# The patch product of a small vision tower: four-pass fp32 matmuls replaced by three fp32r products of high and low parts

### What does this kernel compute?

```python
# x: (32, 3, 112, 112) float32; 49 patches of 16 x 16 x 3 per image, 1568 tokens, D = 128
patches = images.reshape(B, C, NH, P, NH, P).transpose(0, 2, 4, 1, 3, 5).reshape(B, NPATCH, 768)
x = patches @ W_patch + b_patch + pos_embed            # the product that is changed
coords, spinor = x @ W_coord + b_coord, x @ W_spinor + b_spinor
K0 = jnp.sum(spinor * spinor, axis=-1)
x_enh = (coords @ W_embed + b_embed) * K0[..., None] + x
h = (layernorm(x_enh) * gamma + beta) @ W_out + b_out
h = h + attention(layernorm(h))                        # 8 heads, 49 tokens an image
h = h + experts(layernorm(h))                          # 2 shared and 64 routed experts, top 6
```

### Which lines change?

The weights and each of the 24 patch tiles (128x392) are written as a high part, rounded to fp32r by ScalarE, and a low part, the difference, by VectorE (tiles 0 to 3 of a chunk) and GpSimd (tiles 4 and 5). The parts live in buffers of the expert loop, as a ring of eight tiles; a tile is free once its three products are done. TensorE multiplies high by high, low weights by high tile, and high weights by low tile. ScalarE writes the high tiles of chunks 1 and 2 between its stage 1 of chunk 0 and that of chunk 1, the first half of chunk 3 right behind them, and the second half in the next wave, behind stage 1 of chunk 1 and stage 2 of chunk 0. VectorE writes its low tiles of chunks 1 and 2 ahead of embed(1), and those of chunk 3 ahead of embed(2).

```diff
--- before.py
+++ after.py
@@ -171,7 +171,9 @@
         woutT_mm, woutT_ready, fold_mm, fold_ready = sem("woutT_mm"), sem("woutT_ready"), sem("fold_mm"), sem("fold_ready")
         bq1_ready, qbias_ready, band_ready = sem("bq1_ready"), sem("qbias_ready"), sem("band_ready")
         pads_ready, zeros_ready = sem("pads_ready"), sem("zeros_ready")
-        x0_mm, x0_ready = sem("x0_mm"), sem("x0_ready")
+        wpatch_high, wpatch_low, tile_high, tile_low, tile_low2, tile_mm = (
+            sem("wpatch_high"), sem("wpatch_low"), sem("tile_high"), sem("tile_low"), sem("tile_low2"), sem("tile_mm"))
+        x0_ready = sem("x0_ready")
         cs_mm, spinco_ready = sem("cs_mm"), sem("spinco_ready")
         man_mm, xman_ready, xmk_ready, xenh_ready = sem("man_mm"), sem("xman_ready"), sem("xmk_ready"), sem("xenh_ready")
 
@@ -225,6 +227,17 @@
         kflat = kT[:, :, :].rearrange("p a b -> p (a b)")
         qhead = qbuf[:, :, :, :].rearrange("p a b (i s) -> p (a b i s)", s=2 * SEQ).rearrange("p (i t s) -> p i t s", t=2, s=SEQ)
         chunk = [slice(c * CW, (c + 1) * CW) for c in range(CH)]
+
+        wph = wh[:, :, :].rearrange("p a b -> p (a b)")
+        wpl = wl[:, :, :].rearrange("p a b -> p (a b)")
+        wpflat = wpatch[:, :, :].rearrange("p a b -> p (a b)")
+        RING = 2 * CH
+        DVE_TILES = 4
+
+        def tile_of(i, high):
+
+            a, b = (hidh, x2h) if high else (hidl, x2l)
+            return (a if i % RING < CH else b)[:, i % CH, :]
 
         def bcast(ap, axis, count):
             ap = ap.unsqueeze(axis)
@@ -343,17 +356,22 @@
 
         @block.tensor
         def _(pe):
-            pe.wait_ge(s_wpatch, 16)
+            pe.wait_ge(wpatch_low, 1)
 
             def patch_product(c):
-                pe.wait_ge(s_pat[c], 16)
                 if c == 3:
                     pe.wait_ge(fold_ready, 2)
                 for k in range(KT):
-                    if c == 0 and k == KT // 2:
-                        pe.wait_ge(s_pat_rest, 16)
-                    last = pe.matmul(bA[c][:, 0:CW], wpatch[:, k, :], pat[:, k, chunk[c]], start=(k == 0), stop=(k == KT - 1))
-                last.then_inc(x0_mm, 1)
+                    i, at = c * KT + k, slice(k * P, (k + 1) * P)
+                    pe.wait_ge(tile_high, i + 1)
+                    pe.matmul(bA[c][:, 0:CW], wph[:, at], tile_of(i, True), start=(k == 0), stop=False)
+                    pe.matmul(bA[c][:, 0:CW], wpl[:, at], tile_of(i, True), start=False, stop=False)
+                    if k < DVE_TILES:
+                        pe.wait_ge(tile_low, c * DVE_TILES + k + 1)
+                    else:
+                        pe.wait_ge(tile_low2, c * (KT - DVE_TILES) + k - DVE_TILES + 1)
+                    last = pe.matmul(bA[c][:, 0:CW], wph[:, at], tile_of(i, False), start=False, stop=(k == KT - 1))
+                    last.then_inc(tile_mm, 1)
 
             def folded_biases():
 
@@ -695,8 +713,33 @@
         def _(act):
 
             act.preload_act_table_set("natural_log_exp_and_others")
-            act.wait_ge(s_weights, 16)
-            act.wait_ge(s_consts, 16)
+            act.wait_ge(s_wpatch, 16)
+            act.activation(wph[:, :], wpflat[:, :], ACT.Copy).then_inc(wpatch_high, 1)
+
+            def high_tiles(c, first, count):
+
+                for k in range(first, first + count):
+                    i = c * KT + k
+                    if k == 0:
+                        act.wait_ge(s_pat[c], 16)
+                    if c == 0 and k == KT // 2:
+                        act.wait_ge(s_pat_rest, 16)
+                    if i >= RING:
+                        act.wait_ge(tile_mm, i - RING + 1)
+                    act.activation(tile_of(i, True), pat[:, k, chunk[c]], ACT.Copy).then_inc(tile_high, 1)
+
+            def split_patches(c):
+                if c == 0:
+                    high_tiles(0, 0, KT)
+                    act.wait_ge(s_weights, 16)
+                    act.wait_ge(s_consts, 16)
+                elif c == 1:
+                    high_tiles(1, 0, KT)
+                    high_tiles(2, 0, KT)
+                elif c == 2:
+                    high_tiles(3, 0, KT // 2)
+                else:
+                    high_tiles(3, KT // 2, KT // 2)
 
             def take_spinco(c):
                 act.wait_ge(cs_mm, c + 1)
@@ -743,7 +786,7 @@
                 squares(1, c)
                 take_h1(c)
 
-            stages = (None, take_spinco, take_manifold, lambda c: squares(0, c), lambda c: deviation(0, c), None, centred_h1,
+            stages = (split_patches, take_spinco, take_manifold, lambda c: squares(0, c), lambda c: deviation(0, c), None, centred_h1,
                       lambda c: deviation(1, c), None, take_q)
 
             def split_gate_up(p, hs, after=None):
@@ -931,6 +974,18 @@
 
         @block.vector
         def _(dve):
+            def low_tiles(c):
+
+                for k in range(DVE_TILES):
+                    i = c * KT + k
+                    dve.wait_ge(tile_high, i + 1)
+                    if i >= RING:
+                        dve.wait_ge(tile_mm, i - RING + 1)
+                    dve.tensor_tensor(tile_of(i, False), pat[:, k, chunk[c]], tile_of(i, True).bitcast(F32), ALU.subtract).then_inc(tile_low, 1)
+
+            dve.wait_ge(wpatch_high, 1)
+            dve.tensor_tensor(wpl[:, :], wpflat[:, :], wph[:, :].bitcast(F32), ALU.subtract).then_inc(wpatch_low, 1)
+            low_tiles(0)
             dve.wait_ge(s_weights, 16)
             dve.tensor_scalar(posb[:, :], w(W_POS, SEQ), w(V_PATCH, 1), None, ALU.add).then_inc(posb_ready, 1)
             dve.tensor_tensor(bq1[:, :], w(V_BQ, 1), w(V_OCR, 1), ALU.add).then_inc(bq1_ready, 1)
@@ -945,9 +1000,14 @@
 
             def embed(c):
 
+                if c == 1:
+                    low_tiles(1)
+                    low_tiles(2)
+                elif c == 2:
+                    low_tiles(3)
                 if c == 0:
                     dve.wait_ge(posb_ready, 1)
-                dve.wait_ge(x0_mm, c + 1)
+                dve.wait_ge(tile_mm, (c + 1) * KT)
                 dve.tensor_tensor(x0[:, c, :].rearrange("p (a b) -> p a b", a=CI), bA[c][:, 0:CW].rearrange("p (a b) -> p a b", a=CI),
                                   bcast(posb[:, :], 1, CI), ALU.add).then_inc(x0_ready, 1)
                 if c == 0:
@@ -1154,6 +1214,17 @@
             pool.memset(half[:, :], 1.0 / SHARED).then_inc(half_ready, 1)
             pool.memset(mhalf[:, :], -0.5).then_inc(mhalf_ready, 1)
 
+            def low_tiles():
+                for c in range(CH):
+                    for k in range(DVE_TILES, KT):
+                        i = c * KT + k
+                        pool.wait_ge(tile_high, i + 1)
+                        if i >= RING:
+                            pool.wait_ge(tile_mm, i - RING + 1)
+                        pool.tensor_tensor(tile_of(i, False), pat[:, k, chunk[c]], tile_of(i, True).bitcast(F32), ALU.subtract).then_inc(tile_low2, 1)
+
+            low_tiles()
+
             def square(n, c):
                 pool.wait_ge(rstd_ready[n], c + 1)
                 pool.tensor_tensor(rstd2[:, c, :], rstd[:, c, :], rstd[:, c, :], ALU.mult).then_inc(rstd2_ready[n], 1)
```

### Where does the old version spend its time?

The page is one execution under the profiler, slowest core; times in us unless marked ns, Lnnn a source line. Parts: engine busy times, 40 slices in busy tenths (PEclk is TensorE's granted clock), DMA queues, the critical chain, the costliest instruction groups (busy, mean ns, idle before and its releaser), DMA issues.

```text
span 349.4 us, 7135 instructions
## 1 busy us (share of the span) xinstructions
PE 332.1 (95%) x1955; PEld 283.0 (81%) x1955; DVE 227.0 (65%) x467; ACT 209.8 (60%) x490; POOL 258.0 (74%) x271
## 2 busy tenths in 40 slices
PE   3999998899999999999999999999999999999994
PEld 2553446677687888899999999999999999999992
DVE  0223898667876577766766766766766766766665
ACT  1116886767566455576676666666666666766762
POOL 1000355875846557899999999999999999999992
PEclk9999999999989589999999999999999999999998
DMA  8940000000020202996576566567566567556102
GB/s 294 383 122 2 0 1 1 24 24 3 0 60 2 58 23 47 239 237 166 122 165 168 122 172 163 119 170 163 124 169 164 124 153 178 127 159 173 34 0 94
DMA packets 15280, 39.77 MB, mean 114 GB/s; under 512 B 2072, under 2 KB 11040, under 8 KB 15264
## 3 DMA queue, kind: packets, MB, share of 16 engines
q1 hardware_dynamic: 15264, 39.58, 42.8%
HBM read 38.36 MB, written 1.20 MB: 113 GB/s over the span
## 4 chain that ended last, share of the span: by engine, by line
PE 78%; DVE 8%; ACT 4%; issue 3%; DMA 3%; POOL 2%; SPq 1%; POOLq 0%; DVEq 0%; ACTq 0%
PE bank L572 20%; PE bank L563 14%; PE bank L565 13%; PE bank L564 13%; PE bank L355 4%; DMA pat<-patches 3%; PE bank L434 2%; PE bank L473 1%; PE bank L518 1%; PE bank L454 1%; PE bank L534 1%; PE bank L425 1%; PE bank L443 1%; POOL hid L1234 1%; DVE ssum L1003 1%
## 5 line engine op out<-in xcount | busy, mean ns | idle before, releaser
L1234 POOL TENSOR_TENSOR hid<-prod,pat 128x392 f32<-128x392 f32 x128 | 144.4, 1148 | 13.9 <-DVE prod L1076 11.7
L1082 DVE TENSOR_TENSOR hidl<-hid,hidh 128x392 fp32r<-128x392 f32 x132 | 85.6, 649 | 66.5 <-PE bank L572 33.4
L854 ACT ACTIVATE hidh<-hid 128x392 fp32r<-128x392 f32 x132 | 69.8, 529 | 69.3 <-POOL hid L1234 69.1
L563 PE MATMUL bank<-x2h,wh 128*128 128x392 f32 x264 | 94.1, 356 | 0.0
L565 PE MATMUL bank<-x2h,wl 128*128 128x392 f32 x264 | 90.9, 344 | 0.0
L564 PE MATMUL bank<-x2l,wh 128*128 128x392 f32 x264 | 90.7, 344 | 0.0
L1076 DVE TENSOR_TENSOR prod<-bank,act_g 128x392 f32<-128x392 f32 x132 | 73.9, 561 | 2.9 <-ACT act_g L848 2.7
L848 ACT ACTIVATE act_g<-bank 128x392 f32<-128x392 f32 x132 | 64.4, 489 | 7.3 <-PE bank L565 6.0
L563 PEld LDWEIGHTS bank<-x2h,wh 128*128 128x128 f32 x264 | 50.1, 190 | 4.7 <-issue 0.7
L564 PEld LDWEIGHTS bank<-x2l,wh 128*128 128x128 f32 x264 | 50.4, 191 | 0.0
L565 PEld LDWEIGHTS bank<-x2h,wl 128*128 128x128 f32 x264 | 50.2, 190 | 0.0
(11 more groups left out here) (142 smaller groups left out, 415.4 us busy)
## 6 DMA issues: line engine op xcount, KB each, us to landing
pat<-gate_scratch SPq DMA_DIRECT2D x60, 392.0 KB, 5.2
wraw<-experts SPq DMA_DIRECT2D x33, 192.0 KB, 2.4
pat<-patches SPq DMA_DIRECT2D x3, 1176.0 KB, 12.2
pat<-patches SPq DMA_DIRECT2D x2, 588.0 KB, 4.9
pat<-gate_scratch SPq DMA_DIRECT2D x12, 98.0 KB, 2.7
out<-xman SPq DMA_DIRECT2D x4, 196.0 KB, 2.1
wts<-weights SPq DMA_DIRECT2D x1, 691.0 KB, 6.7
cst<-consts SPq DMA_DIRECT2D x1, 520.5 KB, 7.0
```

The costliest lines, as they stand in the source:

```text
L563: pe.matmul(b[:, 0:CW], wh[:, hs, a:a + P], x2h[:, c, :], start=True, stop=False)
L854: act.activation(hidh[:, slot, :], hid[:, s, :], ACT.Copy).then_inc(hidh_ready, 1)
L1082: dve.tensor_tensor(hidl[:, slot, :], hid[:, s, :], hidh[:, slot, :].bitcast(F32), ALU.subtract).then_inc(hidl_ready, 1)
L1234: pool.tensor_tensor(hid[:, s, :], prod[:, s, :], gate, ALU.mult).then_inc(hid_ready, 1)
```

### How fast was the old version?

| | |
|---|---|
| median of three runs | 353.59 us |
| profiled execution, its own time | 351.31 us |
| its span | 349.4 us |
| PE busy | 332.1 us (95%) |
| DVE, ACT, POOL busy | 227.0, 209.8, 258.0 us |
| patch product, L355 | 48 records, 18.3 us busy, 4% of the chain that ended last |
| PE busy 0 to 27.7 us | 22.0 us, of which 5.7 us at the head wait for the first patches |
| PE busy 27.7 to 60 us | 29.8 of 32.3 us |
| granted clock | 0.977 on average, 1.00 in every stretch looked at but 90 to 140 us (0.86) |

### What happened to the run time?

Run time went up by 1.4%.

| | before | after |
|---|---|---|
| median | 348.38 us (8 runs, the first three among them) | 354.45 us (8 runs) |
| ratio after/before | | 1.0145 (95%: 1.0104 to 1.0186) |
| profiled execution, its span | 351.31 us, 349.4 us | 367.76 us, 365.6 us |
| embed(3) starts, which ends the patch products | 27.71 us | 34.57 us |
| first gate/up matmul of the expert loop | 101.7 us | 108.6 us |

The change made the kernel 1.45% slower, about 5 us (0.0145 x 348.4; 3.6 to 6.5 us by the interval).

A forecast was written before the change was run, and what follows sets the result against it. TensorE was taken to bound the patch products, saving 3.6 us over 24 tiles, but the three-engine loop would end patch product 3 at 30.6 instead of 27.7 us; about 2.9 us carried to the end give 356.5 us, range 353.6 to 359.5.

The forecast's parts named there:

- the direction, and what decides it: Whole kernel: 356.5 us; chances 0.40 slower by over 1%, 0.54 within 1%, 0.06 faster by over 1%.
- the loop TensorE, ScalarE, VectorE ahead of the last patch product: Stage 1 of chunk 1 (to 23.3 us), evictions (25.1), high tile (25.7), low part (26.3), embed(2) and fold copies (27.4).
- the hand-overs behind patch product 2: From patch product 2's end at about 22.2 us, through three engines, to fold copies done at 27.4 us.
- The middle one: Patch tiles: ScalarE's high part takes 0.53 us, as slow as three matmuls; twelve tiles last to 20.8 us.
- that the delay is carried whole: Behind patch product 3: later stages follow one another, so about 2.9 us are carried to the end.
- the end of patch product 2: GpSimd's last two low parts and the last matmul end at about 22.2 us, 0.6 us later than before.
- the length of the last patch product: Patch product 3 takes 3.2 instead of 4.2 us and ends at 30.6 instead of 27.7 us.
- The way out that was named: The granted clock's drop between 90 and 140 us (0.86) does not come, giving about 350 us; no separate chance.

The follow-up runs named there:

- the first trace: The changed kernel's first profiled execution, against the kernel before: span 365.6 us against 349.4; ratio of the kernel 1.0145.
- the second trace: The changed kernel measured once more, nothing altered, against the kernel before on the same chip: 354.24 us against 349.81, ratio 1.0107.

### Why was the prediction right in direction and too small in size?

**The main cause.** The change made the patch products end 6.2 to 6.9 us later (embed of the last chunk starts at 33.9 and 34.6 us instead of 27.7), and that delay reaches the expert loop undiminished: its first matmul starts at 108.0 and 108.6 us instead of 101.7. It is mainly a delay of hand-overs. In the first trace 2.4 us of it are there when patch product 2 ends (23.97 us instead of 21.55), as patch product 1 started 1.8 us late behind ScalarE's first high tile, and both then waited for low parts; 2.9 us arise between that end and the start of the last patch product, and 1.6 us in the last patch product, which ran at half clock (0.8 in the second trace). The last patch product waits for copies that VectorE makes behind a low tile, whose high tile stands on ScalarE behind three evictions of earlier stages. With ScalarE writing those high tiles ahead of the evictions, the kernel took 350.8 us instead of 354.2 (before: 349.8); with all low tiles moved to VectorE as well, the first matmul of the loop started at 102.4 us, 0.7 us from where it was before the change. The whole time of that last kernel did not follow as cleanly: four of its ten executions took 348.4 to 349.4 us, as before the change (348.8), and six took 353.2 to 353.7, the profiled one of these with a granted clock of 0.61 to 0.70 from 100 to 120 us.

**Right: the direction, and what decides it.** The prediction was that three fp32r products save only 0.15 us a tile, that making the parts is as slow as multiplying them, and that the loop TensorE, ScalarE, VectorE ahead of the last patch product costs more than that. The first and the last of these the traces show: three products start 0.53 to 0.54 us apart at full speed, and the hand-overs behind patch product 2, forecast at 5.2 us from its end to the start of patch product 3, measured 4.8 (23.97 to 28.72). The middle one held for another engine than the one named: ScalarE, priced at 0.53 us a high tile, wrote them at 0.44 us and was through with the twelve of chunks 1 and 2 at 19.74 us, not 20.8; the slow one was VectorE. And slower by over 1%, which came true (1.0104 to 1.0186), had been given a smaller chance (0.40) than within 1% (0.54).

**Right, as far as the expert loop: that the delay is carried whole.** Seven traces (the changed kernel twice, and five variants of it) give the same lateness at embed(3) and at the first gate/up matmul: 6.86 and 6.9 us, 6.23 and 6.3, 2.74 and 2.8, 8.55 and 8.6, 5.05 and 5.1, 0.70 and 0.7, 5.49 and 5.5. From there to the end it can't be followed, as the clock behind it differs between executions; the 5.0 us of the ratio (3.6 to 6.5) agree with 6.2 to 6.9 only at their upper end.

**A step that failed: the end of patch product 2.** Forecast 22.2 us, measured 23.97. The sum took 0.65 us for a low part on VectorE and 0.86 on GpSimd, had GpSimd's end last, and did not ask what they do to each other. While both wrote low tiles of two SBUF inputs, one took 1.18 us on VectorE (four in 4.73 us) and 1.28 us on GpSimd (four in 5.10); alone VectorE needed 0.50 us (four in 1.99). With all low tiles on VectorE patch product 2 ended at 22.1 us. For GpSimd the page of the kernel before had a nearer operation than the one of 0.86 us, which reads one tile twice:

```profile
L1234 POOL TENSOR_TENSOR hid<-prod,pat 128x392 f32<-128x392 f32 x128 | 144.4, 1148 | 13.9 <-DVE prod L1076 11.7
```

It reads two tiles, and takes 1.15 us beside a busy VectorE. The Trainium skill, page GPSIMD Engine Reference, section Specifications, says that GpSimd's SBUF interfaces are shared with VectorE, with contention for VectorE instructions that have two SBUF inputs. By that rule low tiles split over both engines gain little; the trace agrees, with 0.50 us alone and 1.18 us beside each other. The half clock from 17 to 20 us in the first trace did not add to it: VectorE wrote its four tiles without a pause, and TensorE waited 0.38 us for the last of them, at 22.45 us.

**The step that failed by more: the length of the last patch product.** Forecast 3.2 us, measured 5.1 to 5.9 from its start to embed(3). The 0.18 us per product was read in the expert loop, at a granted clock of 1.00; here it was 0.5 for 3 to 5 us, and a product took 0.33 us. That is a miss of 1.9 to 2.7 us. With the idle stretch ahead of it filled with other matmuls, or closed by the earlier high tiles, it took 3.5 us, at full speed. So the idle stretch of 2.8 us most likely cost the clock as well, and the late start is paid twice. The Trainium skill, page TensorE: Matmul & The Clock Gate, Part 1, says that TensorE's default is the throttled clock, and that activity releases it. The six traces with three products agree: full speed in the three in which TensorE had stood still for 1 us or less ahead of the last patch product, half speed at once or after 1 us in the three in which it had stood still for 2.8 to 3.7 us. One trace, with unsplit fp32 products, does not: after 2.8 us without work it ran at full speed.

**The sum.** 2.9 us were forecast. The late end of patch product 2 adds 1.8, the shorter hand-overs take off 0.4, and the longer patch product 3 adds 1.9 to 2.6: 6.2 to 6.9 us in the traces. The medians, 354.45 and 348.38 us, lie 6.1 us apart, and the ratio gives 5.0. The forecast time of 356.5 us lies near the measured one only because the 353.59 us that it set out from were above the later median of the same kernel (348.38 us); that is luck.

**The way out that was named** (no drop of the clock between 90 and 140 us, about 350 us) did not come: the drop is there before and after the change. It varies by execution: in one kernel the ten times fell into two groups 4 to 5 us apart, and the changed kernel's eight went from 352.5 to 367.8 us.

**Open.** Whether the kind of product or chance kept the clock at 1.00 behind the 2.8 us gap in the one trace with fp32 products was not settled. Nor was it why the half clock at 15 to 21 us came in four traces and stayed away in the two with all low tiles on VectorE, though all six had the same 1.9 us wait ahead of patch product 1.

### What carries over to other kernels?

When a matmul is given operands that other engines must make first, write down each engine's order up to the first consumer: a producer that stands behind an eviction of the same wave turns a saving on TensorE into a round trip through three engines. Price two-input SBUF work on VectorE and GpSimd at what it takes while the other runs, and price matmuls behind a gap at half speed as well; one wait can cost both its own length and the clock after it. Where single times of one kernel differ by more than the effect, compare the same event (here the first matmul of the loop) in the traces.

### What did the runs show of the hardware that was not expected?

- VectorE's 128x392 subtraction of two SBUF tiles: 0.50 us alone, 1.18 us while GpSimd does the same; GpSimd's 1.0 us alone (two in 2.02 us), 1.28 us beside VectorE. Together they made eight tiles in 5.5 us (16.88 to 22.40 us, of which VectorE waited 0.5 for its first high tile); VectorE alone made eight in 3.9 (16.10 to 20.00 us).
- After 2.77 us without work TensorE began patch product 3 at half speed in one execution, and at full speed for 1 us and then at half speed in another, of the same kernel.
- The granted clock reads 1.00 in the first stretch of a run although matmuls stand at twice their later distance there (0.65 us between weight loads of the fp32 product, against 0.33); with the product starting 1.2 us later than before the change, that lasted until 13 us instead of 9.1.
